# Dense attention layer: order of the running maximum on VectorE, place of the transposes on TensorE, and two accumulator banks

**Trace summary.** One profiled execution on the slowest core, in us unless ns is written; L12 is line 12 of the kernel. 1 busy time (PEld: TensorE's weight loads), 2 busy tenths in 40 slices (PEclk: granted clock), 3 DMA queues, 4 the chain that ended last, 5 costly groups with the idle time before them and its releaser, 6 DMA issues.

```text
span 2788.5 us, 53359 instructions
## 1 busy us (share of the span) xinstructions
PE 2630.6 (94%) x21506; PEld 2578.5 (92%) x21506; DVE 2164.3 (78%) x3080; ACT 762.5 (27%) x987; POOL 667.2 (24%) x379
## 2 busy tenths in 40 slices
PE   4899999999999998999999988999999979999998
PEld 3799999999999997999999988999999969999998
DVE  5877777777777775888888877888888778887877
ACT  5555555666555556000000000111111010000000
POOL 0377666777776672000000000000000000000000
PEclk8999999999999999999999998999999989999999
DMA  6766665666666650222222221222222212222222
GB/s 252 253 202 197 198 200 191 189 211 192 203 196 203 201 171 2 69 69 69 69 69 69 69 69 53 69 69 69 69 75 70 79 36 77 78 69 70 85 69 80
DMA packets 69661, 329.74 MB, mean 118 GB/s; under 512 B 6320, under 2 KB 7216, under 8 KB 68784
## 3 DMA queue, kind: packets, MB, share of 16 engines
q1 hardware_dynamic: 69424, 326.26, 35.5%
HBM read 279.84 MB, written 46.40 MB: 117 GB/s over the span
## 4 chain that ended last, share of the span: by engine, by line
PE 91%; DVE 5%; issue 2%; ACT 1%; DMA 1%; DVEq 0%; SPq 0%; POOL 0%; ACTq 0%
PE ps L496 56%; PE ps L432 19%; PE ps L404 4%; PE ps L405 4%; PE ps L406 4%; DVE ps L819 1%; PE ps L363 1%; PE ps L366 1%; PE ps L353 1%; DVE part_max L823 1%; PE ps L421 1%; DVE stats L737 0%; ACT arena L602 0%; DVE arena L753 0%; PE ps L413 0%
## 5 line engine op out<-in xcount | busy, mean ns | idle before, releaser
L930 DVE SCALAR_TENSOR_TENSOR arena<-arena,T,key_hi 128x768 f32<-128x768 uint8 (+1 forms) x1152 | 1144.0, 1016 | 273.2 <-PE ps L496 268.2
L496 PEld LDWEIGHTS ps<-U,arena 128*128 128x128 f32 x9216 | 1037.3, 193 | 24.1 <-issue 14.2
L496 PE MATMUL ps<-U,arena 128*128 128x129 f32 x9216 | 1039.0, 276 | 21.1 <-DVE arena L930 21.1
L339 POOL TENSOR_TENSOR arena<-arena,maxb 128x768 f32<-128x768 f32 x372 | 666.4, 1851 | 391.7 <-ACT maxb L626 391.7
L432 PE MATMUL ps<-U,arena 128*128 128x129 f32 x4608 | 575.8, 275 | 5.6 <-DVE X L844 4.2
L432 PEld LDWEIGHTS ps<-U,arena 128*128 128x128 f32 x4608 | 563.6, 192 | 10.3 <-issue 8.6
L810 DVE SCALAR_TENSOR_TENSOR arena<-stage,ps 128x768 f32<-128x768 int32 x384 | 366.0, 953 | 227.8 <-PE ps L432 223.1
L496 PEld LDWEIGHTS ps<-stage,arena 128*128 128x128 f32 x4608 | 518.6, 192 | 13.9 <-issue 8.4
L496 PE MATMUL ps<-stage,arena 128*128 128x129 f32 x4608 | 519.8, 276 | 11.4 <-DVE arena L930 11.4
L819 DVE TENSOR_TENSOR ps<-ps,arena 128x768 f32<-128x768 f32 x368 | 352.8, 959 | 0.1
L618 ACT ACTIVATE stage<-stage 128x1536 uint8<-128x1536 int32 x192 | 283.8, 1479 | 209.8 <-DMA stage<-adj_dram 209.6
(11 more groups left out here) (96 smaller groups left out, 748.8 us busy)
## 6 DMA issues: line engine op xcount, KB each, us to landing
stage<-adj_dram SPq DMA_DIRECT2D x192, 768.0 KB, 5.1
key_hi<-mask_scr SPq DMA_DIRECT2D x96, 1152.0 KB, 5.6
mask_scr<-stage SPq DMA_DIRECT2D x64, 576.0 KB, 6.4
G<-g_scr SPq DMA_DIRECT2D x14, 384.0 KB, 6.9
X<-x_dram SPq DMA_DIRECT2D x4, 768.0 KB, 9.2
arena<-keys_dram SPq DMA_DIRECT2D x1, 3072.0 KB, 17.6
g_scr<-key_lo SPq DMA_DIRECT2D x8, 384.0 KB, 2.8
U<-values_dram SPq DMA_DIRECT2D x1, 3072.0 KB, 15.1
```

The costliest lines, as they stand in the source:

```text
L339: pool.tensor_tensor(pair(n), pair(n), maxb[:, b % 2, :].unsqueeze(1).to_broadcast([P, 2, WA]), ALU.subtract).then_inc(sub_done, 1)
L496: mm = pe.matmul(bank(2 * s + c // 3, 512)[:, (c % 3) * E:(c % 3 + 1) * E], pring[:, j % RING, c * P:(c + 1) * P], U_of[l][:, j, :], start ...
L930: dve.scalar_tensor_tensor(out=pring[:, j % RING, :].rearrange(two, h=2), in0=R[:, ds(q * WG, WG)].rearrange(two, h=2), scalar=T[:, j:j + ...
```

**Starting point.**

| | before |
|---|---|
| median of 3 runs | 2789.3 us |
| the profiled execution's own time | 2790.33 us |
| its span in the profile | 2788.5 us |
| TensorE busy | 2630.6 us (94%) |
| VectorE busy | 2164.3 us (78%) |
| ScalarE busy | 762.5 us (27%) |
| GpSimd busy | 667.2 us (24%) |
| TensorE's share of the chain that ended last | 91% |

**Reference program.**

```python
h = jnp.maximum(_layernorm(x, axis=-1), 0.0)
anchor_adj = jnp.einsum('md,de,ne->mn', h, weight, input)   # 6144 x 6144
scores = jnp.where(adj > 0, anchor_adj, NEG_PAD)
atten = jax.nn.softmax(scores / TEMPERATURE, axis=1)
x = x + atten @ input
# three more layers follow, with rank-one scores, masked by the same adj
```

**Modification.** On VectorE, the maximum of pair n now stands directly behind the masking of pair n; before, it stood behind the masking of pair n + 1. So the reduction of a block's maximum now comes before the first masking of the next block. The column maximum moves from behind the masking of pair 1 to behind the masking of pair 0, and `take`, which adds the finished accumulator to the output, moves from ahead of the masking of pair 3 to behind the maximum of pair 6.

On TensorE, the transposes move from behind the scores of pair 1 to ahead of the scores of pair 2, behind one more accumulation; the broadcast stays behind the scores of pair 2. For the last block, both stand around the last accumulation of the block before. The accumulator uses bank 6 and bank 7 in turn, each block's maximum passes through the bank that the same block accumulates in later, and the last block's maximum uses bank 0.

```diff
@@ -199,6 +199,14 @@
         run_max = ps[:, 4 * 512:6 * 512].rearrange("p (q w) -> p q w", q=2)[:, :, 0:WA]
         last_block = (BLOCKS_A - 1) * PAIRS
 
+        def acc_bank(b, n):
+
+            return bank(6 + b % 2, n)
+
+        def max_bank(b):
+
+            return bank(0 if b == BLOCKS_A - 1 else 6 + b % 2, WA)
+
         def by_vector(n):
 
             return n >= last_block and n % 2 == 1
@@ -409,8 +417,10 @@
             def row_max_t(b):
 
                 pe.wait_ge(part_ready, b + 1)
+                if 2 <= b < BLOCKS_A - 1:
+                    pe.wait_ge(num_taken, b - 1)
                 for c in range(SUB_A):
-                    mm = pe.transpose(bank(7, WA)[:, c * P:(c + 1) * P], part_max[:, c * P:(c + 1) * P],
+                    mm = pe.transpose(max_bank(b)[:, c * P:(c + 1) * P], part_max[:, c * P:(c + 1) * P],
                                       identF[:, :])
                 mm.then_inc(mT_ready, 1)
 
@@ -418,18 +428,18 @@
 
                 pe.wait_ge(mc_ready, b + 1)
                 for c in range(SUB_A):
-                    mm = pe.matmul(bank(7, WA)[:, c * P:(c + 1) * P], max_c[:, c:c + 1].to_broadcast([P, P]),
+                    mm = pe.matmul(max_bank(b)[:, c * P:(c + 1) * P], max_c[:, c:c + 1].to_broadcast([P, P]),
                                    identF[:, :], start=True, stop=True)
                 mm.then_inc(mb_ready, 1)
 
             def av(n):
                 b, t = n // PAIRS, n % PAIRS
                 pe.wait_ge(exp_done, n + 1)
-                if t == 0 and b > 0:
-                    pe.wait_ge(num_taken, b)
+                if t == 0 and b > 1:
+                    pe.wait_ge(num_taken, b - 1)
                 for q in range(2):
                     for c in range(SUB_A):
-                        mm = pe.matmul(bank(6, 512)[:, c * E:(c + 1) * E], pair(n)[:, q, c * P:(c + 1) * P],
+                        mm = pe.matmul(acc_bank(b, 512)[:, c * E:(c + 1) * E], pair(n)[:, q, c * P:(c + 1) * P],
                                        U0[:, 2 * t + q, :], start=(t == 0 and q == 0 and c == 0),
                                        stop=(t == PAIRS - 1 and q == 1), skip_group_check=True)
                 mm.then_inc(av_done, 1)
@@ -442,24 +452,31 @@
 
             pe.wait_ge(key_split, 2)
             pe.wait_ge(g_made, BLOCKS_A)
-            def column_max(n):
-
-                if n >= PAIRS and n % PAIRS == 1:
+
+            def at_turn(n):
+
+                late = 4 if n >= STEPS else 2
+                return PAIRS <= n < STEPS + PAIRS and n % PAIRS == late
+
+            for n in range(AHEAD):
+                if at_turn(n):
                     row_max_t(n // PAIRS - 1)
-                if n >= PAIRS and n % PAIRS == 2:
+                gen(n)
+                if at_turn(n):
                     row_max_b(n // PAIRS - 1)
-
-            for n in range(AHEAD):
-                gen(n)
-                column_max(n)
             pe.wait_ge(val_in, 16)
             pe.wait_ge(wx_ready, 1)
             for m in range(STEPS):
+                n = m + AHEAD
+                if n >= STEPS and at_turn(n):
+                    row_max_t(n // PAIRS - 1)
                 av(m)
-                if m + AHEAD < STEPS:
-                    gen(m + AHEAD)
-                if m + AHEAD < STEPS + PAIRS:
-                    column_max(m + AHEAD)
+                if n < STEPS and at_turn(n):
+                    row_max_t(n // PAIRS - 1)
+                if n < STEPS:
+                    gen(n)
+                if at_turn(n):
+                    row_max_b(n // PAIRS - 1)
                 if m in (STEPS - 6, STEPS - 3, STEPS - 1):
                     turn_block(0, (m - STEPS + 6 + 1) // 3)
 
@@ -623,7 +640,7 @@
                 act.wait_ge(mb_ready, b + 1)
                 if b >= 2:
                     act.wait_ge(sub_done, (b - 1) * PAIRS)
-                act.activation(maxb[:, b % 2, :], bank(7, WA), ACT.Copy).then_inc(mb_copied, 1)
+                act.activation(maxb[:, b % 2, :], max_bank(b), ACT.Copy).then_inc(mb_copied, 1)
 
             def exps(n):
                 if by_vector(n):
@@ -825,18 +842,18 @@
 
             def column_max(b):
                 dve.wait_ge(mT_ready, b + 1)
-                dve.tensor_reduce(max_c[:, :], bank(7, WA).rearrange("p (c w) -> p c w", w=P), AX.X,
+                dve.tensor_reduce(max_c[:, :], max_bank(b).rearrange("p (c w) -> p c w", w=P), AX.X,
                                   ALU.max).then_inc(mc_ready, 1)
 
             def sub(n):
                 dve.wait_ge(mb_copied, BLOCKS_A)
-                dve.tensor_tensor(pair(n), pair(n), bank(7, WA).unsqueeze(1).to_broadcast([P, 2, WA]), ALU.subtract
+                dve.tensor_tensor(pair(n), pair(n), max_bank(BLOCKS_A - 1).unsqueeze(1).to_broadcast([P, 2, WA]), ALU.subtract
                                   ).then_inc(sub_dve, 1)
 
             def take(b):
 
                 dve.wait_ge(av_done, (b + 1) * PAIRS)
-                acc = bank(6, SUB_A * E).rearrange("p (c k) -> p c k", k=E)
+                acc = acc_bank(b, SUB_A * E).rearrange("p (c k) -> p c k", k=E)
                 dve.reciprocal(den_r[:, 0:SUB_A], acc[:, :, D]).then_inc(rden_ready, 1)
                 dve.wait_ge(rden_ready, b + 1)
                 for c in range(SUB_A):
@@ -846,17 +863,15 @@
                 mm.then_inc(num_taken, 1)
 
             for n in range(STEPS):
-                if n >= RING_S and (n - RING_S) % PAIRS == PAIRS - 1:
-                    take((n - RING_S) // PAIRS)
+                b, t = n // PAIRS, n % PAIRS
                 mask_scores(n)
-                if n >= PAIRS and n % PAIRS == 1:
-                    column_max(n // PAIRS - 1)
-                if n >= 1:
-                    keep_max(n - 1)
-                if n >= 1 and n % PAIRS == 0:
-                    row_max(n // PAIRS - 1)
-            keep_max(STEPS - 1)
-            row_max(BLOCKS_A - 1)
+                if t == 0 and b >= 1:
+                    column_max(b - 1)
+                keep_max(n)
+                if t == PAIRS - 1:
+                    row_max(b)
+                if t == AHEAD - PAIRS + 1 and b >= 2:
+                    take(b - 2)
             column_max(BLOCKS_A - 1)
             take(BLOCKS_A - 2)
             for n in range(last_block, STEPS):
```

**Outcome.** Change in run time: -1.7%.

| | before | after |
|---|---|---|
| median | 2790.0 us (4 runs, 2787.8 to 2791.0) | 2741.8 us (4 runs, 2739.1 to 2744.2) |
| ratio | | 0.9828, 95% interval 0.9811 to 0.9845 |
| span of the profiled execution | 2788.5 us | 2739.5 us |

The change saved 48.2 us, 1.7%.

A forecast was written before the change was run, and what follows sets the result against it. TensorE was taken to set the pace in the first layer, losing 38.1 us in waits at 15 block boundaries. Sum: 2789.3 - 38 + 4 = about 2755 us, range 2749 to 2765 us.

The forecast's parts named there:

- 4 us were kept back: Added back to the forecast time: about 3 us at the last block and about 1 us for gaps on VectorE.
- That TensorE bounds the first layer and loses its time at the block boundaries: First layer: TensorE runs without a gap between block boundaries, VectorE follows it, and time is lost at the 15 boundaries.
- That all three waits of TensorE go: Block boundaries: the waits before transposes and broadcast and for the accumulator all go, 38.1 us in all.
- That the three waits are worth 28.5, 5.4 and 4.2 us, 38.1 us in all: TensorE's idle time over the stage: 28.5 us for transposes, 5.4 us for the broadcast, 4.2 us for the accumulator.
- That the row maximum would come 0.95 us earlier, and that the later transposes had to cover the rest: Each boundary: VectorE's order brings 0.95 us of the 1.85 us wait; one more accumulation covers the remaining 0.90 us.
- That about 3 us of the last block's wait return as a wait for the first exponentials: Last block: no scores are left to hide behind, so about 3 us of its wait come back.
- That about 1 us is lost to gaps between a masking and the maximum directly behind it: VectorE: gaps of about 0.05 us over the 28 pairs it bounds before the accumulation starts, about 1 us.
- The way to end slower, VectorE standing in the column maximum and masking too late: Following score steps wait for masking, 5 us at each of 15 boundaries, ending about 2830 us; slower overall given 0.02.

**Why the prediction was wrong.**

The forecast was 35 us of gain, and the kernel gained 48.2 us. The step that failed is the price of TensorE's stops: they were taken as the idle time recorded ahead of the matmuls, 38.1 us at 15 boundaries, and 4 us were kept back. Ending them saved 46 us at 14 of the boundaries alone.

The main cause of the 48.2 us is VectorE's new order: it takes the first masking of the next block, and that masking's wait for TensorE, out of the chain from a block's last scores to its row maximum. The row maximum comes 2.28 us earlier, and TensorE's stops for the transposes and for the broadcast vanish at the 14 boundaries ahead of the last. With this order alone put into the kernel before, the time fell by 39.9 us, from 2788.2 to 2748.4 us. The second accumulator bank brings most of the rest: with one bank again, the changed kernel took 2747.1 us instead of 2741.8 us. The later place of the transposes brings nothing beside the new order (2743.0 us without it), though alone it brings 31.2 us; so with VectorE's old order put back into the changed kernel only 11.0 us were lost.

- **That TensorE bounds the first layer and loses its time at the block boundaries** was right. After the change, a boundary costs 0.98 us, all of it the matmuls of transposes and broadcast, and the rounds of one pair between the boundaries keep their 2.41 us.
- **That all three waits of TensorE go** (ahead of the transposes of the row maximum, ahead of the broadcast of the column maximum, and for the accumulator) was right: none of the three has a row in the trace after.
- **That the three waits are worth 28.5, 5.4 and 4.2 us, 38.1 us in all**, is the step that failed. These are the idle times ahead of the matmuls, counted from the recorded end of the matmul before. Without the last block they come to 34.2 us at 14 boundaries; by the starts of the matmuls, the 14 became 46 us shorter, 3.31 us each. In an undisturbed stream one score matmul is recorded with 0.34 us and the next one starts 0.18 us after it, so a delay begins before the recorded end, and the idle row shows it too small. Read from the starts, with the work of the transposes and of the broadcast taken off, the stop at the transposes was 2.01 us where the row says 1.85 us, the one at the broadcast 0.60 us instead of 0.45 us, and the accumulator's 0.35 us instead of 0.20 us. These are 2.96 of the 3.31 us. Of the rest, 0.18 us is the spacing of transposes and broadcast (1.16 us before, 0.98 us after), and 0.10 us lies in the round behind the accumulator's stop (2.47 us before, 2.37 us after).
- **What came nearer to the size** are the waits of the weight loads: 51.2 us before and 3.5 us after, 47.7 us less, with 48.2 us saved. The matmuls waited 38.1 us before and 3.3 us after, 34.8 us less. It was alike with one move alone in the kernel before. VectorE's new order saved 39.9 us; the weight loads waited 40.6 us less, the matmuls 32.2 us less. The later transposes saved 31.2 us; the weight loads waited 29.7 us less, the matmuls 23.9 us less. The weight loads are no exact measure either: with one bank put back into the changed kernel they waited 7.2 us, and 5.3 us were lost.
- The Trainium skill bears on this, in "Perfetto Trace Analysis". The section "Tensor Engine Instruction (MATMUL, LD_WEIGHTS)" says that the profiler estimates the end of a matmul. The section "Identifying the Most-Contended Engine" says that, to judge how near TensorE is to its roofline, the busy share of its weight loads is a good measure and that of its matmuls is not. That is said of busy time and not of waits; the traces here agree in kind, with 47.7 us and 34.8 us for the 48.2 us saved.
- **That the row maximum would come 0.95 us earlier, and that the later transposes had to cover the rest**, was wrong too, though it did not move the total. It comes 2.28 us earlier. Only the busy time of the masking was counted; the 0.58 us that it waits for TensorE, and the last maximum's old place behind it, belong to the chain as well. The transposes at their old place never waited with the new order, and the kernel took 2743.0 us.
- **That about 3 us of the last block's wait return as a wait for the first exponentials** was right: 3.3 us in the trace after, where 2.6 us for the row maximum and 1.3 us for the accumulator stood before. But this boundary did not gain the 0.9 us that were left of it: from the first accumulation of the last block but one to the end of the layer's last accumulation it took 91.6 us before and 92.0 us after.
- **That about 1 us is lost to gaps between a masking and the maximum directly behind it** was of the right kind: these gaps sum to 12.7 us over 368 maxima, 0.035 us each. No loss by them is seen: the first accumulation starts at 116.51 us after and at 116.66 us before. What they would cost alone was not measured.
- **The way to end slower, VectorE standing in the column maximum and masking too late**, was seen in its first half only. VectorE stands there 20.1 us in all, about 1.3 us a boundary, but no score matmul between 150 and 1040 us waits for a masking.
- The Trainium skill ("Perfetto Trace Analysis", section "Matmuls") advises that independent groups of matmuls rotate through PSUM banks, so that one is read out while the next runs. The traces agree, and give it a size here: with one bank again each of 14 boundaries became 0.46 us longer, and the measured time 5.3 us.

**What to carry to other kernels.**

Ahead of a wait, look at what the waited-for engine does in between: an instruction that is itself paced by the waiting engine adds its wait, not only its busy time, to the chain, and moving it behind the chain frees both. What a stop of TensorE costs is read from the distance of the starts of the same instruction in a disturbed and an undisturbed round, and the waits of the weight loads come near it; the idle time ahead of a matmul fell short in every run here. When two moves remove the same stop, undoing one shows little of its worth, so put each in alone as well.

**What the runs showed that was not expected.**

Behind some stops, TensorE's granted clock fell to the lower of its two levels, 1.2 GHz instead of 2.4 GHz. Busy time by engine in short stretches (us; busy of PE, PEld, DVE, ACT and POOL; granted clock; DMA share; GB/s), kernel before, with the accumulation in that stretch:

```profile
293.50:297.00 3.50, 3.50 (x17) 3.50 (x16) 1.26 (x2) 0.00 (x0) 0.00 (x0) 0.52 0.27 111
```

```profile
293.27 2.43 PE L432 MATMUL ps<-U,arena 128*128 128x129 f32 x12
```

The accumulation took 2.43 us instead of 1.50 us, right behind the 1.85 us of idleness at the transposes. A second boundary shows the same (0.54 from 665.5 to 669.2 us); the others ahead of the last block, with stops of the same length, don't. The kernel after has no such stretch between 140 and 980 us, but one behind its 3.35 us wait at the last block:

```profile
993.50:997.00 3.50, 3.50 (x19) 3.50 (x18) 3.50 (x5) 3.11 (x5) 3.50 (x3) 0.51 0.00 0
```

With VectorE's new order alone, the same accumulation waits 1.27 us, and the clock stays at 1.00 (999.5 to 1003.0 us). So the two low stretches that the change removed at the boundaries, 0.8 to 0.9 us each by the longer time of the accumulation, are a small part of the gain, and one comes back at the last block. What decides whether a stop lowers the clock was not tried.
